# Row gathers in buffers of 4 instead of 16: a round of four buffers holds 2048 rows instead of 8192

## The chip, the cores and the metric

The kernel runs on one core of a Trainium2 chip. The metric is the device time of one execution in microseconds (us), the median of three runs. Beside it stands one profiled execution, with its span (first to last recorded instruction) and its own time.

## The reference, cut to what matters

The kernel computes a graph block with three parts on 6250 nodes of 256 features: a message-passing layer (100,000 edges), a linear-attention mixer, and a layer in which four experts are weighted by scores that come out of a small graph attention over 131,072 edges. Only the last part is touched. In short:

```python
h = (x_flat @ W_gat).reshape(M, HEADS, NUM_EXPERTS)      # 4 heads x 4 numbers
a_src = (h * att_src).sum(-1); a_dst = (h * att_dst).sum(-1)
src, dst = edge_index[0], edge_index[1]                   # and a loop per node
e = leaky_relu(a_src[src] + a_dst[dst], 0.2)
alpha = softmax of e over the edges that share a dst
agg = segment_sum(h[src] * alpha[:, :, None], dst)        # 16 numbers per node
scores -> top 2 of 4 experts, softmax weights; out = sum over experts of g * expert(x)
```

For every edge the kernel needs a row of 20 numbers (`ROWC`: 4 values of `a_src`, 16 of `h`) of the edge's source node.

## The kernel before, in words

Nodes lie in 49 tiles of 128 (`NT`), so node numbers below 6272 are covered; edge destinations are drawn below 8192, and those from 6272 up are of no use to any node. An earlier stage sorts the edges by destination and writes the list of source nodes in that order to `order` in DRAM (131,072 entries). It also counts in-edges (`deg`), forms the start of each node's run (`off`), and from that `reach`: the start of node 6272's run plus 31, which is the last row of the sorted list that a later read of 32 rows per node can touch (L1724, L1726).

The stage of interest is `gat_edges_and_experts` (L1891 to L2065). It does two independent things side by side in one block, and the next stage, `attend_and_combine`, begins when both are done, by a barrier of all engines:

- GpSimd (POOL) and SyncE (SP) build `erow`, the edge rows in sorted order. There are `R3` = 4 buffers. SP loads a buffer's list `gi` from `order`; POOL gathers with `MB` indirect DMAs, each fetching 128 rows of 80 bytes (one per partition) from `row_dram` into `er`; SP stores the buffer to `erow` and loads the list for the same buffer's next turn. Four buffers are a round: 4 x 128 x `MB` rows. The number of rounds is `reach // (R * P * MB)` plus one, computed at run time (L1928). A buffer's next gathers wait for its list (`s_idx`) and its store (`s_put`).
- TensorE, ScalarE and VectorE run the four experts over all nodes and store the results to `eo_dram`. Their weights are loaded by SP ahead of its first store.

```python
def gather(j, r):                                        # POOL, L1934
    pool.wait_ge(s_idx[r], j * 16 + 16)
    pool.sem_inc(s_go, 1)
    pool.wait_ge(s_put[r], j * 16)
    pool.sem_inc(s_go, 1)
    for b in range(MB):
        pool.indirect_dma_start(er[:, r, b, :], None, M["row_dram"], ...).then_inc(s_get[r], 16)
# SP, in a loop over j and r: store(j, r), then list_of(j + 1, r)
sp.wait_ge(s_get[r], j * (16 * MB) + 16 * MB)            # L1958, ahead of the store
```

`attend_and_combine` then fetches for each node 32 rows of `erow` (L2203), one turn per 32 in-edges of the node with the most, and the rest of its work follows from there. Rows of `erow` that are never written hold zeros: `gine_windows`, early in the kernel, clears the whole tensor from an SBUF tile `none` in one DMA (L465).

Of the kernel before, what the change touches and what calls it, by code (L numbers as in the profile page):

```python
# [17 lines left out]
P = 128  # L18
# [17 lines left out]
E2 = 131072  # L36
# [4 lines left out]
ROWC = HEADS + HC  # L41
SLOTS = 32
NBIN = 8192
MB = 16
R3 = 4
S3 = E2 // (P * MB)
CB = -(-S2 * B // S1)
HID = 4 * D
EH = 2 * D
# [47 lines left out]
def build(nc, A, out):  # L97
    with ExitStack() as ctx:
# [33 lines left out]
        with ExitStack() as first:  # L132
            def early(name, shape, dt=F32):
                return first.enter_context(nc.sbuf_tensor(name, shape, dt))

            M["zT"] = early("zT_all", [P, KD, AGR])
            M["src1"] = early("src1", [W1E, (S1 + 2) * B], I32)
            M["dst1"] = early("dst1", [W1E, S1 * B])
            M["near"] = early("near", [W1E, S1 * B])
            M["rest"] = early("rest", [P, 1], I32)  # L140
            M["dst2"] = early("dst2", [P, S2 * B])
            M["hi"] = early("hi", [P, S1 * CB])
            M["lo"] = early("lo", [P, S1 * CB])
            norm_and_indices(nc, A, M)
            gine_windows(nc, A, M)
            rest = nc.values_load(M["rest"][0:1, 0:1], min_val=0, max_val=1,
                                  skip_runtime_bounds_check_because="it is the largest of flags that are 0 or 1")
            with nc.If(rest > 0):
                clear_table(nc, M)
                gine_rest(nc, A, M)  # L150
                add_table(nc, M)
            mixer_context(nc, A, M)
# [170 lines left out]
def gine_windows(nc, A, M):  # L323
# [5 lines left out]
    with ExitStack() as ctx:  # L329
        def sb(name, shape, dt=F32):  # L330
            return ctx.enter_context(nc.sbuf_tensor(name, shape, dt))
# [19 lines left out]
        msg = sb("msg", [W1E, 2, B, D])  # L351
        ii = xg[:, 0, 0:HB, :].rearrange("p b d -> p (b d)").bitcast(I32)
        assert HB * D == S2 * B
        none = sb("none", [P, MB * ROWC])
        hot_hi = sb("hot_hi1", [P, 2, CB, NHI], BF16)
        hot_lo = sb("hot_lo1", [P, 2, CB, P], BF16)

# [2 lines left out]
        s_clr = sem("s_clr")  # L360
# [21 lines left out]
        with nc.Block() as block:  # L382
            @block.sync
            def _(sp):
                sp.dma_start(we[0:ED, :], A["We"]).then_inc(s_w, 16)
                sp.dma_start(we[ED:ED + 1, :], mm(A["be"], 1)).then_inc(s_w, 16)
                with sp.Fori(0, S1 // 2) as i:
                    for q in range(2):

                        sp.wait_ge(s_e[q], i * 2)  # L390
                        sp.dma_start(eaT[0:ED, q, :, :].rearrange("c b e -> c (b e)"),
                                     A["eaT"][:, bass.ds((i * 2 + q) * (B * W1E), B * W1E)]).then_inc(s_ea[q], 16)
# [68 lines left out]
            @block.scalar  # L461
            def _(act):

                act.wait_ge(s_none, 1)
                act.dma_start(M["erow"][0:E2 * ROWC, :].rearrange("(s p n) o -> p s (n o)", p=P, n=MB * ROWC),  # L465
                              none[:, None, :].broadcast_to([P, S3, MB * ROWC])).then_inc(s_clr, 16)
                act.dma_start(M["erow"][E2 * ROWC:, :].rearrange("(k c) o -> k (c o)", c=ROWC), none[0:SLOTS, 0:ROWC]).then_inc(s_clr, 16)
                with act.Fori(0, S1 // 2) as i:
                    for q in range(2):
                        for h in range(2):  # L470
                            act.wait_ge(s_sum, 4 * i + (2 * q + h + 1))
                            nc.scalar.activation(msg[:, q, h * HB:(h + 1) * HB, :], msg[:, q, h * HB:(h + 1) * HB, :], ACT.Relu).then_inc(s_msg, 1)  # L472
                for q in range(2):
                    act.wait_ge(s_cnt[q], S1 // 2)
                nc.scalar.activation(M["deg"][:, :], ps_cnt[:, :], ACT.Copy).then_inc(s_all, 1)
                act.wait_ge(s_clr, 32)
# [823 lines left out]
def nodes_and_order(nc, A, M):  # L1300
# [11 lines left out]
    with ExitStack() as ctx:  # L1312
# [122 lines left out]
        with nc.Block() as block:  # L1435
# [252 lines left out]
            def _(dve):  # L1688
# [17 lines left out]
                def offsets():  # L1706
# [18 lines left out]
                    z.last()  # L1725
                    z.done(nc.vector.tensor_scalar(M["reach"][:, :], reachf[:, :], float(R3 * P * MB), None, ALU.max))  # L1726

# [163 lines left out]
def gat_edges_and_experts(nc, A, M):  # L1891
# [4 lines left out]
    with ExitStack() as ctx:  # L1896
        def sb(name, shape, dt=F32):
            return ctx.enter_context(nc.sbuf_tensor(name, shape, dt))

        sem = semaphores(nc, ctx)  # L1900

        gi = sb("gi2", [P, R, MB], I32)
        er = sb("er2", [P, R, MB, ROWC])
# [527 lines left out]
```

## Time and profile before

| what | value |
|---|---|
| median of three runs | 3414.81 us (3413.7 to 3415.87) |
| the profiled execution's own time | 3415.02 us |
| its span | 3413.0 us |
| busy PE / DVE / ACT / POOL | 71% / 48% / 20% / 51% |

The shares are means over stages with different limits. Between about 2060 and 3110 us of the span only the stage above runs, so its limit is to be read from rows of that stretch alone. "Idle before, releaser" in a row is the time an engine stood still ahead of an instruction and what ended it; "issue" means that nothing recorded held it up. SPq and POOLq are the sequencers of SP and POOL.

### The profile page before, as it was taken

To read this page: it belongs to the slowest core of one execution; us is meant where nothing else is said; L and a number is where in the kernel's file an instruction comes from. 1 tells how busy PE (TensorE), PEld (TensorE's weight loads), DVE (VectorE), ACT (ScalarE), POOL (GpSimd) and SP (SyncE) were. 2 spreads that over 40 slices of the span, in tenths; PEclk is the share of its full clock that TensorE was granted. 3 is DMA by queue.
4 is the path that set the end of the run, shared out by engine and by line. 5 is a ranking of instruction groups with operands and counts; after the bars stand their busy time and mean duration, and the time that the engine had idled before them with its cause. 6 is when DMAs were issued, how large, how long until landed. Compare 5 with 4: busy or idle time off the path is not lost. (4 is left out here: it accounts for less than half of the span.)

```text
span 3413.0 us, 36213 instructions
## 1 busy us (share of the span) xinstructions
PE 2415.3 (71%) x11996; PEld 1841.7 (54%) x11996; DVE 1637.6 (48%) x3136; ACT 678.1 (20%) x983; POOL 1756.2 (51%) x1794
## 2 busy tenths in 40 slices
PE   2788888888885666899998875899899896000007
PEld 2777777777775445566666553555555554000006
DVE  8666666666664565666768970000000000002884
ACT  1122222222221222233323221111111111000105
POOL 0677777777774000123223126777777777774211
PEclk8899999989997898899999987999999998555559
DMA  5644444444445113001111004222222222114316
GB/s 190 221 133 131 130 133 130 132 129 133 130 132 164 43 63 117 32 25 50 50 37 38 25 25 93 66 47 61 66 47 61 63 49 49 18 16 169 100 50 254
DMA packets 186251, 307.46 MB, mean 90 GB/s; under 512 B 48914, under 2 KB 127784, under 8 KB 184394
## 3 DMA queue, kind: packets, MB, share of 16 engines
q0 software_dynamic: 69952, 133.84, 16.4%
q1 hardware_dynamic: 68058, 115.54, 10.5%
q10 hardware_dynamic: 48176, 57.28, 5.1%
q8 instruction: 32, 0.52, 0.1%
q14 instruction: 33, 0.27, 0.0%
HBM read 228.72 MB, written 77.81 MB: 90 GB/s over the span
## 5 line engine op out<-in xcount | busy, mean ns | idle before, releaser
L1941 POOL DMA_INDIRECT er<-row_dram,gi x832 | 785.2, 944 | 272.4 <-issue 253.3
L405 POOL DMA_INDIRECT xg<-xn_dram,gidx x784 | 741.7, 946 | 239.7 <-issue 235.2
L429 PE MATMUL ps_e<-we,eaT 65*128 65x256 f32 x1568 | 414.1, 410 | 75.3 <-DVE msg L552 67.1
L1995 PE MATMUL ps_em<-xT,ew 128*128 128x512 f32 (+1 forms) x832 | 373.3, 608 | 122.2 <-DMA xT<-x3T_dram 122.2
L2063 DVE TENSOR_TENSOR eo<-ps_en,eb_r 128x1024 f32<-128x1024 f32 (+1 forms) x52 | 60.5, 1163 | 768.8 <-PE ps_en L2004 768.8
L448 PEld LDWEIGHTS ps_a<-inwin,msg 128*128 128x128 f32 x3136 | 417.2, 207 | 18.3 <-ACT msg L472 5.6
L448 PE MATMUL ps_a<-inwin,msg 128*128 128x128 f32 x3136 | 416.6, 290 | 4.9 <-ACT msg L472 4.9
L2224 PE MATMUL ps_c<-eo,dgm 128*128 128x256 f32 x294 | 68.0, 388 | 459.2 <-ACT dgm L2180 455.5
L429 PEld LDWEIGHTS ps_e<-we,eaT 65*128 65x128 f32 x1568 | 298.5, 200 | 140.9 <-DVE msg L552 96.7
L552 DVE TENSOR_TENSOR msg<-ps_e,xg 128x1024 f32<-128x1024 f32 x196 | 239.0, 1220 | 279.4 <-DMA xg<-xn_dram,gidx 279.4
L472 ACT ACTIVATE msg<-msg 128x1024 f32<-128x1024 f32 x196 | 207.1, 1057 | 796.9 <-DVE msg L552 764.2
L2004 PE MATMUL ps_en<-ew,hid 128*128 128x256 f32 x1568 | 344.8, 379 | 0.0
L1488 POOL TENSOR_SCALAR hg<-hg,mv,rs 128x256 f32<-128x256 f32 x49 | 72.6, 1491 | 527.3 <-DVE rs L1267 464.1
L1995 PEld LDWEIGHTS ps_em<-xT,ew 128*128 128x128 f32 x832 | 164.7, 206 | 311.6 <-issue 298.6
L2004 PEld LDWEIGHTS ps_en<-ew,hid 128*128 128x128 f32 x1568 | 297.7, 190 | 55.7 <-issue 17.2
L2224 PEld LDWEIGHTS ps_c<-eo,dgm 128*128 128x128 f32 x294 | 55.9, 194 | 471.3 <-issue 464.0
L2038 ACT ACTIVATE hid<-ps_em,eb 128x512 f32<-128x512 f32 (+1 forms) x208 | 137.3, 663 | 690.4 <-PE ps_em L1995 690.1
L1589 PE MATMUL ps_m<-zT,mw 128*128 128x512 f32 (+1 forms) x416 | 185.1, 604 | 19.4 <-ACT zT L1658 19.4
L1598 PE MATMUL ps_n<-mw,hid 128*128 128x256 f32 x784 | 177.5, 385 | 0.8 <-ACT hid L1664 0.8
L1598 PEld LDWEIGHTS ps_n<-mw,hid 128*128 128x128 f32 x784 | 149.6, 194 | 21.1 <-ACT hid L1664 1.2
L547 DVE TENSOR_TENSOR hot_lo<-ps_io,lo 128x1408 bf16<-128x1408 f32 x98 | 158.3, 1615 | 0.0
L1589 PEld LDWEIGHTS ps_m<-zT,mw 128*128 128x128 f32 x416 | 81.1, 206 | 111.7 <-issue 88.6
(288 smaller groups left out, 2684.9 us busy)
## 6 DMA issues: line engine op xcount, KB each, us to landing
eaT<-in_eaT SPq DMA_DIRECT2D x98, 256.0 KB, 3.9
eo_dram<-eo ACTq DMA_DIRECT2D x48, 512.0 KB, 3.0
eo<-eo_dram SPq DMA_DIRECT2D x12, 2048.0 KB, 13.0
er<-row_dram,gi POOLq DMA_INDIRECT x832, 2.4
xg<-xn_dram,gidx POOLq DMA_INDIRECT x784
xm<-xm_dram SPq DMA_DIRECT2D x24, 512.0 KB, 4.0
erow<-none ACTq DMA_DIRECT2D x1, 10240.0 KB
erow<-er SPq DMA_DIRECT2D x52, 160.0 KB, 1.8
```

The source lines that it names most:

```text
L405: pool.indirect_dma_start(xg[:, q, b, :], None, M["xn_dram"], bass.IndirectOffsetOnAxis(ap=gidx[:, q, b:b + 1], axis=0)).then_inc(s_g[q][b ...
L429: t = pe.matmul(ps_e[h][:, b * D:(b + 1) * D], eaT[:, q, h * HB + b, :], we[:, :], start=True, stop=True)
L448: t = pe.matmul(ps_a[:, q, c * P:(c + 1) * P], msg[:, q, b, c * P:(c + 1) * P], inwin[:, q, b, :], start=False, stop=False, skip_group_che ...
L472: nc.scalar.activation(msg[:, q, h * HB:(h + 1) * HB, :], msg[:, q, h * HB:(h + 1) * HB, :], ACT.Relu).then_inc(s_msg, 1)
L547: nc.vector.tensor_tensor(hot_lo[:, q, :, :], ps_io[:, None, :].broadcast_to([P, CB, P]), M["lo"][:, cols][:, :, None].broadcast_to([P, CB ...
L552: nc.vector.tensor_tensor(msg[:, q, h * HB:(h + 1) * HB, :].rearrange("p b d -> p (b d)"), ps_e[h][:, :], xg[:, q, h * HB:(h + 1) * HB, :] ...
L1589: m = pe.matmul(ps_m[c % 2][:, 0:w], mw1[:, k, c * P:(c + 1) * P], zT[:, k, 0:w], start=(k == 0), stop=(k == KD - 1))
L1598: m = pe.matmul(ps_n[:, t, :], hid[:, c, t * P:(t + 1) * P], mw2[:, c, :], start=(c == 0), stop=(c == KH - 1))
L1941: pool.indirect_dma_start(er[:, r, b, :], None, M["row_dram"], bass.IndirectOffsetOnAxis(ap=gi[:, r, b:b + 1], axis=0)).then_inc(s_get[r], 16)
L1995: m = pe.matmul(ps_m[c][:, 0:w], w1[:, e, k, c * P:(c + 1) * P], xT[:, b, k, 0:w], start=(k == 0), stop=(k == KD - 1))
L2004: m = pe.matmul(ps_n[e % 2][:, t, :], hid[:, e % 2, c, t * P:(t + 1) * P], w2[:, e, c, :], start=(c == 0), stop=(c == KE - 1))
L2038: nc.scalar.activation(hid[:, e % 2, c, 0:w], ps_m[c][:, 0:w], ACT.Gelu, bias=b1[:, e * KE + c:e * KE + c + 1]).then_inc(s_ge, 1)
```

## The change

`MB`, the number of gathers in a buffer, goes from 16 to 4. The gather loop, the list loads and the stores follow it: a list is 128 x 4 numbers, a store 128 x 320 bytes, a round 2048 rows. The floor that `reach` is held above becomes 2048. The clearing of `erow` keeps its former shape by a constant of its own, `MZ` = 16.

```diff
-MB = 16
+MB = 4
 R3 = 4
-S3 = E2 // (P * MB)
+MZ = 16
+S3 = E2 // (P * MZ)
...
-        none = sb("none", [P, MB * ROWC])
+        none = sb("none", [P, MZ * ROWC])
...
                 act.wait_ge(s_none, 1)
-                act.dma_start(M["erow"][0:E2 * ROWC, :].rearrange("(s p n) o -> p s (n o)", p=P, n=MB * ROWC),
-                              none[:, None, :].broadcast_to([P, S3, MB * ROWC])).then_inc(s_clr, 16)
+                act.dma_start(M["erow"][0:E2 * ROWC, :].rearrange("(s p n) o -> p s (n o)", p=P, n=MZ * ROWC),
+                              none[:, None, :].broadcast_to([P, S3, MZ * ROWC])).then_inc(s_clr, 16)
```

## Rows read from the trace of the kernel before

**Rows 1.** The page, slices: 40 equal parts of the span, POOL's busy tenths.

```profile
POOL 0677777777774000123223126777777777774211
```

**Rows 2.** Windows of the stage: each engine's busy time, PEclk, DMA share, GB/s.

```profile
2800.00:2900.00 100.00, 70.33 (x285) 50.60 (x283) 6.60 (x8) 16.37 (x32) 75.62 (x81) 0.86 0.23 45
2900.00:3000.00 100.00, 0.00 (x0) 0.00 (x0) 0.00 (x0) 0.00 (x0) 75.62 (x81) 0.50 0.15 17
```

**Rows 3.** Timeline: start, us, engine, line, what; the stage's last expert work.

```profile
2875.83 0.43 DVE L2063 TENSOR_TENSOR eo<-ps_en,eb_r 128x256 f32<-128x256 f32 x1 [1.30 <-PE ps_en L2004]
```

**Rows 4.** Timeline across the stage's end, POOL, SP and DVE.

```profile
3042.01 60.14 SPq L1959 DMA_DIRECT2D erow<-er  x4
...
3099.30 0.94 POOL L1941 DMA_INDIRECT er<-row_dram,gi  x1 [0.30 <-issue]
3110.29 0.35 SPq L2156 DMA_DIRECT2D bgat_r<-in_bgat  x1
```

**Rows 5.** The gathers of L1941: durations min/median/max in ns, starts, idle, landing.

```profile
L1941 POOL DMA_INDIRECT er<-row_dram,gi x832: 940/944/1188, 2061.7 to 3099.3; - x167
...
  issue: 253.3, 831
...
DMA to landing us min/median/max: 2.3/2.4/4.2
```

**Rows 6.** The later fetches from erow, L2203: count and starts.

```profile
L2203 POOL DMA_INDIRECT el<-erow,at x49: 942/947/1358, 3122.7 to 3285.3; - x49
```

**Rows 7.** POOL's sequencer, the first of the two waits of a buffer (L1937).

```profile
L1937 POOLq EVENT_SEMAPHORE  x52: 17/17/17, 2060.8 to 3065.3; - x52
```

**Rows 8.** The message-passing stage's gathers (L405), idle before them, and waits (L403).

```profile
L405 POOL DMA_INDIRECT xg<-xn_dram,gidx x784: 942/946/1297, 93.2 to 1072.6; - x196
...
  issue: 235.2, 772
...
L403 POOLq EVENT_SEMAPHORE  x98: 17/17/17, 92.3 to 1057.3; - x98
```

**Rows 9.** SP's stores (L1959) and list loads (L1954): issue times, landing.

```profile
L1959 SPq DMA_DIRECT2D erow<-er x52: 332/350/378, 2084.1 to 3101.8; - x52
...
DMA to landing us min/median/max: 1.8/1.8/4.7
...
L1954 SPq DMA_DIRECT2D gi<-order x52: 337/338/697, 2059.2 to 3022.4; - x52
...
DMA to landing us min/median/max: 1.6/1.7/4.7
```

**Rows 10.** Timeline, the stage's first 45 us: gathers, weight loads, first stores.

```profile
2061.74 1.19 POOL L1941 DMA_INDIRECT er<-row_dram,gi  x1 [19.13 <-DMA gi<-order]
...
2068.91 2.23 SPq L1967 DMA_DIRECT2D eb_r<-in_eb  x1
...
2079.51 0.67 ACTq L2025 DMA_DIRECT2D xT<-x3T_dram  x1
...
2080.71 0.94 POOL L1941 DMA_INDIRECT er<-row_dram,gi  x1 [0.30 <-issue]
...
2100.68 0.94 POOL L1941 DMA_INDIRECT er<-row_dram,gi  x1 [0.30 <-issue]
...
2103.17 0.35 SPq L1959 DMA_DIRECT2D erow<-er  x1
...
2103.71 0.34 SPq L1954 DMA_DIRECT2D gi<-order  x1
```

**Rows 11.** SP reads the number of rounds into a register (L1928).

```profile
L1928 SPq TENSOR_LOAD <-reach x1: 487/487/487, 2072.2 to 2072.2; - x1
```

**Rows 12.** Fine windows at the stage's start, columns as in rows 2.

```profile
2074.00:2077.00 3.00, 0.00 (x0) 0.00 (x0) 0.00 (x0) 0.00 (x0) 2.08 (x4) 0.50 1.06 343
2077.00:2080.00 3.00, 0.00 (x0) 0.00 (x0) 0.00 (x0) 0.00 (x0) 2.39 (x3) 0.50 0.33 67
```

**Rows 13.** DMA queue of the gathers, 2040 to 3110 us: packets, MB, share.

```profile
q0 software_dynamic: 26624, 8.57, 11.4%
```

## The prediction

> **What bounds the kernel now.** I read the page's slices first. POOL stands at 7 tenths, without a dent, from slice 26 to slice 36 [rows 1], so a mean share of 51% hides stretches in which it never stops. The windows say what else runs there: up to 2900 us TensorE works beside it, and from 2900 on every other engine has a count of zero [rows 2]. The experts' last work is at 2875.83 us [rows 3]; POOL issues its last gather at 3099.30, and the next stage's first instructions come at 3110.29 [rows 4]. So for some 220 us the whole kernel waits for POOL alone, and the stage is as long as its gathers.
>
> The gathers themselves: 832, from 2061.74 [rows 10] to 3099.30 [rows 4], so (3099.30 - 2061.74) / 831 = 1.2486 us from one to the next: 0.944 busy and 253.3 / 831 = 0.305 ahead of each as "issue" [rows 5]. That is the whole of the stretch; no releaser takes a share. 832 is 13 rounds of 64. The stage is bound by the number of gathers, and nothing in it is bound by data (17 GB/s in the late windows [rows 2]).
>
> **The change, part by part.**
>
> *Number of gathers.* It comes from `reach`, rounded up to whole rounds. The trace bounds reach only to 12 x 8192 = 98,304 up to 106,495. The rest I counted from the reference's edge list: 100,317 of its 131,072 edges end below node 6272, so reach is 100,317 + 31 = 100,348. Old rounds: 100,348 // 8192 = 12, plus one, 13 x 64 = 832, as the trace has it. New rounds: 100,348 // 2048 = 48, plus one, 49 x 16 = 784 gathers. That is close: 49 x 2048 = 100,352, four rows more than reach. The same list has at most 31 edges into one of those nodes, which would give one turn of the later fetches, 49 of them, and there are 49 [rows 6]; a weak sign that I counted the data that the chip sees. Removed: 48 gathers x 1.2486 = 59.9 us, all of it on the path.
>
> *Turns of a buffer on POOL.* 196 instead of 52, each with two waits and two semaphore increments, and 48 loop returns instead of 12. What does one cost? The longest gap ahead of any of the 831 later gathers is 0.31 us (0.305 on average [rows 5]), with 51 turns and 12 returns among them. The reason shows in the sequencer: its last wait for a list is at 3065.3 [rows 7], while the first of that buffer's 16 gathers began at 3099.30 - 15 x 1.2486 = 3080.6. It runs 15 us, 12 gathers, ahead of the engine, and what it does there is free. A nearer row is the message-passing stage, whose loop has 16 gathers a pass, as the new one: there the last wait is at 1057.3, its eight gathers began at 1072.6 - 7 x 1.25 = 1063.9, a lead of 6.5 us only, and the gap is still 235.2 / 772 = 0.305 [rows 8]. Below: nothing. Above: a second 0.305 us at each of 196 turns, 60 us. I take nothing, as both loops show it.
>
> *The ring.* After a buffer's last gather ends, it has to land, be stored, and get its list before the buffer's next gathers. Gather 32 ends at 2101.62 and its store is issued at 2103.17, 1.55 later; the list is issued 0.54 after that [rows 10] and lands 1.7 later; the store lands 1.8 after its issue [rows 9]. The chain is 1.55 + 0.54 + 1.7 = 3.8 us, say 4.1 with the list's own 0.34 of issue. It was hidden behind 48 gathers, 60 us; now it has 12 gathers, 15.0 us. With the longest landings seen (4.2 from the start of a gather, so 3.3 from its end [rows 5], and 4.7 for the list [rows 9], plus 1.3 of issue) it is 9.3 us. Still covered, and if a chain did outrun the cover, POOL would stand still for the excess, and so would the stage. What changes is POOL's sequencer: it can no longer be 12 gathers ahead but about 15.0 - 4.1 = 11 us. Cost: nothing; between nothing and nothing by both rows.
>
> On small transfers the Trainium skill speaks against this change: "DMA: Bandwidth & Descriptors", section "Measured (HBM→SBUF, 128 partitions, SWDGE, issued from GpSimd)", says that transfers below 64 KB are dominated by their descriptors, and the new store is 40 KB, the list 2 KB; its section on the anatomy of a DMA puts about 2.0 us of fixed time on each. Worked out from that page, the chain would be 3 x 2.0 + 0.9 = 6.9 us, an estimate, and the sum the same.
>
> *SP and the DMA engines.* SP issues 196 stores and 196 lists, 0.35 + 0.34 us each [rows 9], about 1.1 us per buffer with its register work, of 4 x 1.2486 = 5.0 us. The late windows, with nothing but this work, have a DMA share of 0.15 in 100 us and 16 engines, so 240 engine-us for 81 gathers [rows 2]. The gathers take 11.4% of 16 engines over 1070 us, 2.35 each [rows 13], 190 together; 50 are left for 5 pairs of store and list, 10 a pair. 196 pairs are 1960 engine-us in 979 us, against 520 before: the share rises by 0.09. Free.
>
> *The start.* Here the cover is thinnest. SP issues all expert weights between the first lists and the first store, an issue taking up to 2.23 us [rows 10], and reads reach at 2072.2 [rows 11]. The first store and the first new list then go at about 2073.3 and 2073.9, behind weights that keep the DMA full until some time in 2077 to 2080 [rows 12]; ScalarE's xT load, which waits for them, is at 2079.51 [rows 10]. The list lands at about 2078 + 1.7 = 2079.7. The 16th gather ends at 2080.71 + 0.94 = 2081.65 [rows 10], so there are 2 us to spare. From above: two issues of 2.23 and a landing of 4.7 give 2073.2 + 4.5 + 4.7 = 2082.4, plus one late restart (the first gather took 1.19 and its successor came 1.49 later), and perhaps the same at the next buffers: 3 us. I take nothing.
>
> *The end* is the same: last gather lands, last store, barrier, 10 us [rows 4]. The clearing of erow keeps its shape and costs what it did. The next stage reads the same rows.
>
> Sum: 3415.02 - 59.9 = 3355.1 for the profiled execution; it is 0.2 above the median, so 3354.9 for the median. **Forecast: 3355 us**, own range 3353 to 3358 (runs of before lie 1.1 us to either side, the start costs up to 3).
>
> **Rivals.**
>
> - *50 rounds* (0.04): if reach is 4 rows more than I counted, 800 gathers, 32 x 1.2486 = 40.0 us saved, 3375 us. For it: the margin is four rows, and the trace cannot tell. Against: my count gives the old number and the one turn.
> - *A price for each turn of a buffer* (0.05): POOL's sequencer needs more time with fewer gathers in hand. With x us at 196 turns the time is 3355 + 196 x; at x = 0.305, one more issue gap, it is 3415 and the whole gain is gone. Against: no gap at 51 and 97 turns in this trace. A middle value, 0.1, gives 3375.
> - *The ring stalls, slower than before* (0.04): chain C longer than the 12 gathers that cover it. A round lasts 4 x 1.2486 + C; 49 of them pass the old 1038.8 us when C > 21.2 - 5.0 = 16.2 us. With C = 18 the stage takes 1127 us, the kernel 3503. If small transfers were simply exposed, 4.1 us at each of 196 turns, it would be 3355 + 804 = 4159. This is where the rule on transfers below 64 KB from the Trainium skill's "DMA: Bandwidth & Descriptors" would lead. Against: 9.3 us by the worst landings seen.
> - *No gain, another engine ends the stage* (0.02): the experts would have to end after 3090. They end at 2876, and the new gathers at 3099.30 - 59.9 = 3039.4, so 163 us of margin are left; also the case in which the rounds do not shrink.
>
> The forecast has 0.85.
>
> **How the numbers follow.** 0.2% is 6.8 us, about what a measurement of this kernel can tell from no change. The range 3351 to 3376 takes in the forecast, the 50 rounds, and a turn price up to 0.1. Faster: 0.85 + 0.04 + 0.04 of the turn price = 0.93. Within 0.2%: 0.03 (no gain, and a turn price near 0.3). Slower: 0.04.
>
> **What the profile after should show.** 784 gathers of L1941, 1.2486 us apart, the last at about 3039.4; no releaser but "issue" ahead of them, apart from up to 3 us near 2082; 196 stores and 196 lists, landing in 1.8 and 1.7; DMA share near 0.24 where it was 0.15; POOL's sequencer waiting for a store or a list with a lead of about 11 us over the engine; experts still ending near 2876. Wrong would be: 800 gathers (my count), gaps of 0.6 every fourth gather (the turn price), or gaps every sixteenth (the ring).

## The result and the profile after

The kernel with buffers of 4 takes 3349.52 us in the median of 8 runs (3344.34 to 3350.74), the one before 3414.07 us (3412.2 to 3419.57, 8 runs). The ratio is 0.9807, 95% interval 0.9797 to 0.9818: 64.6 us less, give or take 3.6. The forecast was 59.9 us less and 3355; the measured time lies 5.5 us under it and 1.5 us under the range of 3351 to 3376. The way and nearly all of the size are right, and some 5 us are unaccounted for in it. The profiled execution took 3348.95 us, its span is 3347.1 us. Lines of the kernel from 46 on have moved down by one.

POOL's slices of the page look as before, still without a dent from slice 26 to slice 36 [rows 1]; a slice is now 83.7 us long instead of 85.3:

```profile
POOL 0677777777776000122322133777777777773311
```

The gathers of L1942 in the same view as [rows 5]:

```profile
L1942 POOL DMA_INDIRECT er<-row_dram,gi x784: 940/944/1188, 2058.9 to 3036.7; - x196
...
  issue: 214.3, 703
  DMA gi<-order: 43.3, 81
```

784 of them, as counted. 43.3 us now stand under the list's landing, which looks like a new wait. It is a change of name and not of length: 18.9 us of it lie ahead of the first gather (19.13 in [rows 10]), and the other 24.4 us in 80 places are 0.305 each, the gap that every gather has anyway. The sequencer does wait for the list now, but it waits far enough ahead of the engine. First to last is 3036.72 - 2058.93 = 977.8 us, 1.2488 apiece, against 1037.6 us of before: 59.8 us less.

The stage's end in the timeline, as [rows 4]:

```profile
3036.72 0.94 POOL L1942 DMA_INDIRECT er<-row_dram,gi  x1 [0.30 <-issue]
3043.12 0.35 SPq L2157 DMA_DIRECT2D bgat_r<-in_bgat  x1
```

From the last gather's start to the next stage it is 6.4 us; it was 10.99. That is where the forecast missed. The whole span splits so:

| stretch (profiled executions) | before | after | change |
|---|---|---|---|
| start to the first gather | 2061.7 | 2058.9 | -2.8 |
| first to last gather | 1037.6 | 977.8 | -59.8 |
| last gather to the next stage | 11.0 | 6.4 | -4.6 |
| next stage to the end | 302.7 | 304.0 | +1.3 |

The first stretch has the same code in every kernel of this study, and in 14 profiles its end lay between 2054.1 and 2067.0 us: that is the spread from one execution to another, and nothing of the change. The last lay between 302.7 and 304.0 us in the same profiles. The medians, over which such spreads cancel, moved by 64.6, which is 59.8 + 4.6.

What fills the third stretch shows in the rows of the block's end, where each engine has a drain, an instruction that closes its part of the block. POOL's is handed over behind the last gather. Of the kernel before, and then of the one after:

```profile
L1931 POOLq DRAIN  x1: 24184/24184/24184, 3085.3 to 3085.3; - x1
L1931 SPq DRAIN  x1: 7/7/7, 3103.7 to 3103.7; - x1
```

```profile
L1932 POOLq DRAIN  x1: 18938/18938/18938, 3023.4 to 3023.4; - x1
L1932 SPq DRAIN  x1: 7/7/7, 3040.9 to 3040.9; - x1
```

Columns: duration in ns, first and last start. Before, POOL's drain ends at 3085.3 + 24.2 = 3109.5, 9.2 us after the last gather's own end (3099.30 + 0.94); after, at 3042.3, 4.7 us after it. SP is done with its last store earlier in both, by 5.8 and 1.4 us; it is not the one waited for. In all 14 profiles of this study the next stage starts 0.7 to 1.0 us after the later of the two drains' ends.

The ring had the room it was said to have. The last wait of POOL's sequencer for a list, and the stores' issue and landing:

```profile
L1938 POOLq EVENT_SEMAPHORE  x196: 17/17/17, 2058.0 to 3021.4; - x196
```

```profile
L1960 SPq DMA_DIRECT2D erow<-er x196: 332/350/378, 2070.7 to 3039.3; - x196
...
DMA to landing us min/median/max: 1.5/1.5/6.1
```

The last buffer's first gather began at 3036.72 - 3 x 1.2488 = 3032.97, so the sequencer was 11.6 us ahead (11 forecast, 15 before [rows 7]). The smaller stores land in 1.5 us instead of 1.8. In the late windows, columns as in [rows 2], the DMA share is 0.17 where it was 0.15; 0.24 was forecast:

```profile
2897.00:2997.00 100.00, 0.00 (x0) 0.00 (x0) 0.00 (x0) 0.00 (x0) 75.59 (x81) 0.50 0.17 17
```

And the start, where the cover is thinnest:

```profile
2070.66 0.38 SPq L1960 DMA_DIRECT2D erow<-er  x1
2071.25 0.35 SPq L1955 DMA_DIRECT2D gi<-order  x1
...
2076.93 0.67 ACTq L2026 DMA_DIRECT2D xT<-x3T_dram  x1
...
2079.15 0.94 POOL L1942 DMA_INDIRECT er<-row_dram,gi  x1 [0.30 <-issue]
```

The list of the first buffer's second turn is issued at 2071.25, behind the weights; POOL's sequencer passes its wait for it at 2077.0, and gather 17, which needs it, starts at 2079.15. The margin is 2.1 us, as forecast, and nothing stalls.

### The profile page after: what moved, and what is told of

It reads as the page before. It is cut to its first block and busy times, and to the rows that moved or that the text cites. A ratio compares the mean times of both kernels' runs of the same rounds, so it can differ in the third digit from the quotient of the medians.

```text
span 3347.1 us, 37533 instructions
## 1 busy us (share of the span) xinstructions
PE 2414.3 (72%) x11996; PEld 1839.5 (55%) x11996; DVE 1637.7 (49%) x3136; ACT 678.1 (20%) x983; POOL 1710.7 (51%) x1746
## 5 line engine op out<-in xcount | busy, mean ns | idle before, releaser
L1942 POOL DMA_INDIRECT er<-row_dram,gi x784 | 740.0, 944 | 257.6 <-issue 214.3
```

## The experiments

Two questions. Is the gain the number of gathers, or do small buffers do something of their own? And what does the drain follow? Unless said otherwise a time is the median of its runs, beside the kernel before on the same chip (3413.89 us for the first four, 3416.16 for the next four).

**Buffers of 4 in a ring of 16.** The buffer of the change, the count of before.

```diff
-R3 = 4
+R3 = 16
```

> Buffers of 4 as in the change, but 16 of them, so that a round is again 8192 rows and 832 gathers run. All theories: the gathers take 831 x 1.2486 = 1037.6 us from first to last. Theory A (the saving is the 48 gathers, and the extra 4.6 us at the stage's end, POOL's drain 9.3 us after its last gather before and 4.7 after, belong to the size of a buffer): drain 4.7 us after the last gather, time 3409.5. Theory B (the extra belongs to the number of gathers issued): drain 9.3 us after, time 3414. Theory C (the drain's length changes from run to run whatever the kernel): no fixed outcome. If smaller buffers by themselves cost or gained something per turn, 208 turns would show it as a spacing other than 1.2486.

3412.47 us, ratio 0.9993 (0.9984 to 1.0002): no change. 832 gathers from 2059.9 to 3097.5, 1.2486 us apart over 208 turns. The size of a buffer is worth nothing by itself, and a turn costs nothing. The drain ended 8.6 us after the last gather, so it stayed near the kernel before: theory B, for this ring.

**Buffers of 16, the last round cut to one buffer.** The buffer of before, the count of the change.

```diff
-                for r in range(R):
-                    gather(last, r)
+                gather(last, 0)
```

and SP likewise, with its waits at the end adapted.

> The kernel before, buffers of 16 in rounds of 64 gathers, but the last round fills one buffer only: 12 x 64 + 16 = 784 gathers, as many as the change. All theories: 783 x 1.2486 = 977.7 us from first to last gather. Theory A (buffer size sets the drain): drain 9.3 us after the last gather, time 3354.2. Theory B (number of gathers): drain 4.7 us after, time 3349.5. A gain well short of 59.9 us would mean that the buffer size itself carries part of the gain.

3347.30 us, ratio 0.9809 (0.9796 to 0.9822), that of the change itself. Drain 5.3 us after the last gather. These two runs form a square: with 832 gathers the drain takes 9.2 (buffers of 16) and 8.6 us (of 4), with 784 it takes 5.3 and 4.7. The count moves it by 3.9 us, the buffer by 0.6. Each of these is one profile. The message-passing stage, the same code with 784 gathers in every kernel here, shows how far a drain varies by itself: 5.5 to 5.6 us in 11 of the 14 profiles, and 5.3, 6.3 and 6.6 in the others. So the 3.9 us are clear of that spread, and the 0.6 us are not.

**Two buffers of 8.**

```diff
-MB = 4
-R3 = 4
+MB = 8
+R3 = 2
```

> Two buffers of 8: a round is 2048 rows again, 784 gathers, and the cover of a buffer's landing, store and list is one other buffer, 8 gathers or 10.0 us, against a chain of about 4.1 us (9.3 by the worst landings seen). Mine: no gap, spacing 1.2486, time 3349.5 to 3354 according to the drain. Rival (the ring already costs something at 15 us of cover, hidden in the mean): with 10 us gaps appear every eighth gather, a few us in all, up to 98 x 0.3 = 29 us.

3362.14 us, ratio 0.9851 (0.9837 to 0.9864), worse than the change. Neither view had this right: no gap at the turns, but six gaps of 2 to 3 us, ahead of gathers 114, 226, 338, 450, 562 and 674, that is every 112, about 142 us. The first, in the timeline:

```profile
2199.24 0.95 POOL L1942 DMA_INDIRECT er<-row_dram,gi  x1 [0.30 <-issue]
2203.26 0.94 POOL L1942 DMA_INDIRECT er<-row_dram,gi  x1 [3.08 <-issue]
```

No releaser, and the sequencer had passed both waits of this buffer 7 us before the gap. And the drain took 9.2 us with 784 gathers, which theory B does not allow in its simple form.

**One buffer of 16.** Nothing covers the chain of landing, store and list.

```diff
-MB = 4
-R3 = 4
+MB = 16
+R3 = 1
```

> One buffer of 16, nothing to cover its chain: 49 rounds of 16 gathers, 784 in all. It prices the chain C that the ring hides: C from the last gather's end to the next round's first gather, in 48 places. By my sum C = 1.55 + 0.54 + 0.34 + 1.7 = 4.1 us plus the restart of a gather of 0.25 us: the idle before the gathers grows by 48 x (4.4 - 0.3) = 197 us, time 3350 + 197 = 3547. By a fixed cost of 2.0 us for each of three transfers, C = 6.9 us and the time 3350 + 317 = 3667. No wait for a list or store, if the chain were nearly free: 3350.

3582.37 us, ratio 1.0502 (1.0488 to 1.0517). One of the 48 places:

```profile
2896.87 0.95 POOL L1942 DMA_INDIRECT er<-row_dram,gi  x1 [0.30 <-issue]
2899.38 0.35 SPq L1960 DMA_DIRECT2D erow<-er  x1
2899.93 0.34 SPq L1955 DMA_DIRECT2D gi<-order  x1
2902.38 0.94 POOL L1942 DMA_INDIRECT er<-row_dram,gi  x1 [4.57 <-DMA gi<-order]
```

The gather ends at 2897.82; its landing, up to the store's issue, takes 1.56, the list is issued 0.55 later and the next gather starts 2.45 after that. The idle time that ended with a list is (247.2 - 18.2) / 48 = 4.77 us on average, against 4.4 expected; the rest of the difference from 3547 are gaps of 3 to 4 us every 113 gathers, six of them again. These 113 gathers take 174 to 179 us here and the 112 of the run before about 142, so the late gathers follow a count and not a time. The chain was sized nearly right. The rival value of 6.9 us took 2.0 us of fixed time for each of three transfers, an estimate after the Trainium skill's "DMA: Bandwidth & Descriptors", section "Anatomy of one DMA — SWDGE (gpsimd) path"; it is too high here, where two of the three transfers are issued by SP and not by GpSimd as in that section. Uncovered, the chain costs 48 x (4.77 - 0.30) = 215 us against the change, which has as many gathers.

**Four rows more.** The rival of 50 rounds.

```diff
-... M["off"][0:1, NT:NT + 1], float(SLOTS - 1), ...
+... M["off"][0:1, NT:NT + 1], float(SLOTS - 1 + 4), ...
```

> The change with reach raised by 4 rows, the rival of 50 rounds made real: 800 gathers, 799 x 1.2486 = 997.6 us from first to last, 20.0 us more than the change. Its time by that is 3349.5 + 20.0 = 3369.5. If POOL's drain after the last gather follows the number of gathers (4.7 and 5.3 us at 784, 9.2 and 8.6 at 832, but 9.2 and 8.8 at 784 in the rings of 2 and 1 buffers), it has a value of its own here, between 4.5 and 9.5.

3373.79 us, ratio 0.9875 (0.9860 to 0.9889): 42.4 us less than before, where the count gives 40.0. 800 gathers, drain 6.0 us after the last, so 3.2 us more come from there. Four rows of reach separate this from the change.

**52 rounds.** `SLOTS - 1 + 3 * R3 * P * MB` in the same place.

> The change with reach raised by 3 rounds: 52 rounds of 16 gathers, 832 as before, with buffers of 4 in a ring of four. By the number of gathers alone 3349.5 + 59.9 = 3409.4 with the change's drain of 4.7 us, and 3413.9 if the drain goes with 832 gathers (9 us). A time clearly below 3409 would say that small buffers save something by themselves, above 3415 that they cost something.

3415.94 us, ratio 1.0000 (0.9992 to 1.0009). With 832 gathers the change has the time of the kernel before, and its drain, 8.6 us. Together with the second run this shows where the gain of the change comes from: all of it hangs on the number of gathers, directly and by the drain.

**Buffers of one gather.**

```diff
-MB = 4
+MB = 1
```

> Buffers of one gather, four of them: 784 gathers as in the change, and three gathers, 3.75 us, cover a chain that the single buffer of 16 has shown to be 4.77 us. So the ring must stall: 4 gathers take 0.94 + 4.77 = 5.7 us and not 5.0, 196 x 0.72 = 141 us more, 3490, and up to some 20 us on top for the gaps of 2 to 3 us every 112 gathers that came up in the rings with little lead. If the chain were the 4.1 us of my sum: 196 x 0.05 = 10 us, 3360. If SP with its two issues per gather (1.1 us of 1.25) is what limits: about 3350.

3706.49 us, ratio 1.0852 (1.0838 to 1.0866), far more than the 3490 expected. From first to last gather it is 1339.6 us, 1.711 apiece:

```profile
L1942 POOL DMA_INDIRECT er<-row_dram,gi x784: 938/942/1188, 2062.8 to 3402.4; - x196
...
  DMA gi<-order: 356.1, 263
  issue: 266.4, 521
```

Four gathers take 6.84 us, which is 5.9 us of chain behind each gather where it was 4.77. The trace says in which step: from a gather's end to its store's issue 2.05 us on average (1.65 in the ring of one buffer of 16), from store to list 0.55 in both, from the list's issue to the gather that needs it 3.30 (2.58). SP is not full, as its recorded instructions fill 53% of the time between the gathers. Why the two steps are longer was not shown. The ring does stall when the cover is less than the chain; that rival's mechanism is real, its place is at 3.75 us of cover and not at 15.

**Buffers of two.**

```diff
-MB = 4
+MB = 2
```

> Buffers of two, four of them: 784 gathers, cover 6 gathers or 7.5 us against a chain of 4.8, so no stall for a list or a store; POOL's sequencer keeps a lead of about 2.7 us. Theory H (one gather in about 113 needs some 10 us from its hand-over by the sequencer to its start, which a lead of 11 us hides and the lead of 6.5 us in the ring of two buffers of 8 did not, leaving gaps of 2 to 3 us): here gaps of 5 to 8 us, six of them, 30 to 48 us, time 3380 to 3398. Rival (those gaps have to do with the ring of two buffers, not with the lead): none here, 3350.

3358.76 us, ratio 0.9840 (0.9827 to 0.9853), 57.4 us less than before. Theory H falls: there is no gap every 113 gathers, with less lead than in the ring of two. What there is instead is one stall at the start, and one gap of 0.6 us later:

```profile
2070.18 0.94 POOL L1942 DMA_INDIRECT er<-row_dram,gi  x1 [0.30 <-issue]
...
2073.31 0.38 SPq L1960 DMA_DIRECT2D erow<-er  x1
2073.90 0.35 SPq L1955 DMA_DIRECT2D gi<-order  x1
...
2079.32 0.67 ACTq L2026 DMA_DIRECT2D xT<-x3T_dram  x1
2080.24 0.94 POOL L1942 DMA_INDIRECT er<-row_dram,gi  x1 [9.11 <-DMA gi<-order]
```

Eight gathers are done at 2071.1, but SP is busy with the weights until 2072, and the list then lands behind them: 9.1 us of gap. This is the stall that the prediction put at 0 to 3 us for a ring of 16 gathers, made real by halving the ring. The drain takes only 2.7 us, with 784 gathers again, and SP's drain at 3052.4 is now the later one, 0.5 us behind POOL's end; the next stage starts 4.9 us after the last gather's start, where it was 11.0. Sum: 50.5 us less from first to last gather and 6.1 at the end make 56.6, against 57.4 measured.

**Where the drain goes: 53, 55, 57 and 60 rounds**, by the same edit as for 52, one execution each, beside 3415.53 us of the kernel before.

> Where the extra 4.6 us come from: POOL's drain after its last gather took 4.7 and 5.3 us with 784 gathers, 6.0 with 800, and 9.2, 8.6 and 8.6 with 832, in rings with a long lead and with buffers of 4 and 16 alike. Here 848 gathers, nothing else changed. Theory L (it grows by 0.08 us a gather throughout): 9.9 us. Theory S (a sawtooth that starts again every 113 gathers or so, the spacing at which gaps came up in the rings with little lead): anything from 0 to 10 us. Time 3349.5 + 64 x 1.2486 = 3429.4 and the longer drain, about 3434.5.

> 880 gathers. Theory L: drain 12.5 us after the last gather, time 3349.5 + 96 x 1.2486 + 7.8 = 3477. Theory S: the drain has dropped somewhere between 832 and 912.

> 912 gathers. Theory L: drain 15.1 us, time 3349.5 + 128 x 1.2486 + 10.4 = 3520. Theory S: back at 5 to 6 us, as it would be 113 to 128 gathers on from 784 and 800.

> 960 gathers. Theory L: drain 18.9 us, time 3349.5 + 176 x 1.2486 + 14.2 = 3583. Theory S: 9 to 10 us, as at 832 to 848, time 3574.

3428.69, 3475.75, 3512.97 and 3570.07 us. The drain of 53 rounds, and its gathers:

```profile
L1932 POOLq DRAIN  x1: 16340/16340/16340, 3105.4 to 3105.4; - x1
```

```profile
L1942 POOL DMA_INDIRECT er<-row_dram,gi x848: 940/944/1188, 2060.8 to 3118.6; - x170
```

3105.4 + 16.34 is 3121.7, 2.2 us after the last gather's end at 3119.5. So early a drain is no longer what the next stage waits for. SP's is later, and sets a floor under the stretch. The next stage starts at 3123.6, 5.0 us after the last gather's start:

```profile
L1932 SPq DRAIN  x1: 7/7/7, 3122.8 to 3122.8; - x1
```

All drains of POOL with a ring of at least 16 gathers and at least four buffers, time from the last gather's end to the drain's end:

| gathers | 784 | 784 | 800 | 832 | 832 | 832 | 848 | 880 | 912 | 960 |
|---|---|---|---|---|---|---|---|---|---|---|
| buffer | 4 | 16 | 4 | 16 | 4 | 4 | 4 | 4 | 4 | 4 |
| us | 4.7 | 5.3 | 6.0 | 9.2 | 8.6 | 8.6 | 2.2 | 4.0 | 6.6 | 2.4 |

The rings outside this table all had 784 gathers and other values: 9.2 us with two buffers of 8, 8.8 with one of 16, 2.7 with four of two, 2.1 with four of one. So at one and the same count the ring matters as much as the count does in the table.

Theory L falls at its first point (2.2 us where it wants 9.9). The sawtooth of theory S fits the table: the drain rises by about 0.08 us a gather from 784 to 832, is back at 2.2 us by 848, rises again to 912 and is back by 960. Its value at 912 was near (6.6 for 5 to 6), the one at 960 missed (2.4 for 9 to 10). Two drops, one between 832 and 848 and one between 912 and 960, are 64 to 128 gathers apart. That holds the 112 or 113 at which the gaps came up, but does not show that both have one cause. Against the 3415.53 us beside them, gathers and third stretch together give +14.0, +97.3 and +153.7 us for 53, 57 and 60 rounds, and +13.2, +97.4 and +154.5 were measured. For 55 rounds they give +54.6 against +60.2, and there the start to the first gather took 5.3 us more than in the profile of before.

## Why the prediction was wrong, point by point

**What bounds the kernel**: right. POOL's gathers, with what follows the last of them, set the stage's end in every profile, the experts never.

**Number of gathers**: right, 784, and 59.8 us for 59.9. The margin of four rows was real: with them it is 3374. As 4 rows more gave a 50th round, and reach itself gave 49, reach is at least 100,348 and below 100,352: the count from the edge list fits.

**Turns of a buffer on POOL at nothing**: right. 208 turns with 832 gathers have 1.2486 us of spacing and the time of before.

**The ring**: right for the change. The chain is 4.6 to 4.8 us where the sum had 4.1; the step that was put too short was the last, from the list's issue to the gather, 2.45 instead of 2.04. It does not matter at 15 us of cover. Where the cover is short it does, and the price there was underrated by more than half (3706 for 3490, buffers of one).

**SP and the DMA engines**: free, as said, but the load was oversized: a share of 0.17 and not 0.24, since I charged the smaller transfers like the large ones.

**The start**: right, a margin of 2.1 us for 2. A ring of 8 gathers falls over it, by 9.1 us.

**The end**: this is the step that failed. "The end is the same: last gather lands, last store, barrier, 10 us" took the 11 us of before as a fixed tail made of the landing and the store, and so put the change of this term at nothing; it measured 4.6 us less, 11.0 to 6.4. The tail was POOL's drain, the last to arrive, and in these rings the drain depends on how many gathers went before. At 832 it stood high on its sawtooth, at 784 it is 4 us lower. That is shown by the square of buffers and counts, by the sweep, and by sums that close: for the change 59.9 + 4.6 = 64.5 against 64.6 measured, for 800 gathers 43.2 against 42.4, for 832 in small buffers 0.7 against 0.2 and 1.4. For the short last round it is 63.8 against 66.6, inside that run's interval of about 4.4 us to either side. The drain's row was in the trace of before, 24.2 us long and ending 6 us after SP's last wait; I read the chain of data and not who came to the barrier last.

**The range**: its lower bound assumed that nothing but noise and the start could move the time on that side. The shortest third stretch in these profiles is 4.9 us, where SP's store comes last, and not 11.0; with an end that could be 6.1 us shorter the range would have begun at about 3349, or 3348 with the 1.1 us between runs.

**Open.** What grows in POOL with the gathers and is let go every 110 or so. It is not the profile's clock, since the kernel's time follows it. It is not the landing of data either: the store after the last gather is issued 1.6 us after its end in both kernels. Why at 784 gathers the drain took 9.2 and 8.8 us in the rings of two buffers and of one, and 2.7 and 2.1 in those with buffers of two and of one gather, was not settled. Nor was why the first two of these rings had gaps every 112 or 113 gathers. Little lead alone does not make them: the ring with buffers of two, with less lead, had none at that spacing, and neither had the message-passing stage, with a lead of 6.5 us as in the ring of two [rows 8], in any profile.

## What to carry to other kernels

When a stage is bound by a count of fixed-price instructions, and the count is a run-time length rounded up to whole rounds, the round is the thing to shrink; the buffers may shrink with it until the ring's cover (gathers in the other buffers) comes near the chain of landing, store and reload, here 4.8 us, and near the longest stall of the engine that feeds it, here the weight loads at the start. Cover above the chain was not enough in every ring: two buffers of 8, with 10 us of it, lost 13 us to late gathers. Cutting only the last round gives the same gain without touching the ring. And read who arrives last at a barrier: a tail of 10 us is a number to take apart, not a constant.

## What the runs showed of the hardware that was not expected

After a long run of indirect gathers POOL's drain ended between 2.1 and 9.2 us after its last gather. In the ring of four buffers of 4 the seven counts tried fit a sawtooth of the number of gathers, 0.06 to 0.08 us a gather on its rising side. In a ring of two buffers of 8, and of one of 16, single gathers came 2 to 4 us late, every 112 or 113 gathers, with no releaser in the profile, 13 us in all for the former. POOL's sequencer ran 12 gathers, 15 us, ahead of its engine where nothing held it (buffers of 16 in a ring of 64 gathers, and buffers of 4 in a ring of 64), so a wait for a list or a store shows in the engine's rows only when it is longer than that lead.
